# Three of fifteen product slots of a 30-step feed-forward scan go from split fp32r to plain fp32

### What does this kernel compute?

```python
def step(h, _):
    h = h + 0.01 * jnp.tanh(h)
    h = h * jax.nn.sigmoid(h)
    h = _layernorm(h, ln_w, ln_b)
    h = jnp.einsum('bsc,dc->bsd', h, W) + b
    return (h, None)

xn = _layernorm(x)
x = x + relu(segment_sum((xn @ w_gnn)[src] * edge_weight, dst)) + attention(xn)
x = x + scan(step, _layernorm(x), length=30)
```

### What does the change do?

`SPLIT` is the tuple of slots, in trips with `xx`, whose product is split. It held all 15 slots, and now leaves out 3, 8 and 13, which is quad 3 in each of the three steps. In these slots ScalarE's copy writes `v_full`, VectorE's `f_low` isn't done, and TensorE multiplies `v_full` with `w_plus` in fp32. The counts that the waits on `low_ready` use follow from `SPLIT`.

```diff
-SPLIT = tuple(range(SLOTS))
+SPLIT = (0, 1, 2, 4, 5, 6, 7, 9, 10, 11, 12, 14)
```

### What did one profiled run look like?

How to read it: one execution, slowest core, us unless ns; L and a number is a source line. 1 busy time by engine, 2 the same in 40 slices (tenths; PEclk the granted TensorE clock), 3 DMA queues, 4 the chain that set the end, 5 groups by cost and what they waited for, 6 DMA issues and landing times.

```text
span 4629.8 us, 96255 instructions
## 1 busy us (share of the span) xinstructions
PE 4091.1 (88%) x29640; PEld 3752.1 (81%) x29640; DVE 3852.2 (83%) x7408; ACT 3522.2 (76%) x5199; POOL 3231.0 (70%) x3713
## 2 busy tenths in 40 slices
PE   0377777799999999999999999999999999888888
PEld 0244444699999989999989999999999999888888
DVE  4355555699999999999999999999999999888887
ACT  3212211598889988898988888898898899888887
POOL 2445555588888888888888888888888886444444
PEclk9989899899999999999999999999999999999999
DMA  6433333222222232222232222223222221100000
GB/s 204 134 99 107 101 106 102 75 79 79 78 74 78 78 99 75 77 79 77 74 94 83 78 74 77 79 79 95 79 79 78 74 78 51 45 1 1 1 1 23
DMA packets 229898, 352.59 MB, mean 76 GB/s; under 512 B 78161, under 2 KB 168382, under 8 KB 229406
## 3 DMA queue, kind: packets, MB, share of 16 engines
q0 software_dynamic: 82496, 224.47, 16.7%
q1 hardware_dynamic: 142873, 117.94, 8.7%
q10 hardware_dynamic: 4037, 3.95, 0.3%
HBM read 307.30 MB, written 38.91 MB: 75 GB/s over the span
## 4 chain that ended last, share of the span: by engine, by line
PE 61%; DVE 18%; issue 8%; another core or an unknown queue 5%; ACT 4%; POOL 2%; DMA 2%; DVEq 0%; ACTq 0%; SPq 0%; POOLq 0%
PE MM L1373 34%; PE TR L1365 11%; PE AGG L1260 11%; DVE st L1115 5%; DVE T L1147 4%; PE XB L1272 3%; DVE v_low L1160 3%; ACT T L755 2%; DVE hot L999 2%; POOL gat L537 1%; PE MM L1296 1%; DVE k_ss L1016 1%; PE XB L1266 1%; DVE sh L1125 1%
## 5 line engine op out<-in xcount | busy, mean ns | idle before, releaser
L537 POOL DMA_INDIRECT gat<-xn_d,src_cur x1700 | 1696.2, 998 | 716.4 <-issue 457.4
L1373 PE MATMUL MM<-w_high,v_high 128*125 128x256 f32 x6000 | 1745.8, 291 | 0.0
L1373 PE MATMUL MM<-w_low,v_high 128*125 128x256 f32 x6000 | 1688.8, 281 | 0.0
L1373 PE MATMUL MM<-w_high,v_low 128*125 128x256 f32 x6000 | 1687.5, 281 | 0.0
L770 ACT ACTIVATE T<-T,sh,rs 125x256 f32<-125x256 f32 x2102 | 1109.9, 594 | 27.5 <-DVE sh L1125 24.3
L1373 PEld LDWEIGHTS MM<-w_high,v_high 128*125 128x125 f32 x6000 | 1120.1, 187 | 0.0
L1373 PEld LDWEIGHTS MM<-w_low,v_high 128*125 128x125 f32 x6000 | 1117.2, 186 | 0.0
L1373 PEld LDWEIGHTS MM<-w_high,v_low 128*125 128x125 f32 x6000 | 1116.1, 186 | 0.0
L1147 DVE SCALAR_TENSOR_TENSOR T<-T,MM 125x1024 f32<-125x1024 f32 x725 | 883.5, 1219 | 236.2 <-ACT T L755 223.3
L1115 DVE BATCH_NORM_STATS2 st<-T 125x6 f32<-125x512 f32 x1500 | 991.5, 702 | 25.8 <-issue 24.6
L1260 PE MATMUL AGG<-gat,hot 128*125 128x256 f32 x3400 | 870.7, 388 | 128.2 <-DVE hot L999 68.4
(11 more groups left out here) (173 smaller groups left out, 2444.8 us busy)
## 6 DMA issues: line engine op xcount, KB each, us to landing
gat<-xn_d,src_cur POOLq DMA_INDIRECT x1700
k_x<-xn_d SPq DMA_DIRECT2D x100, 125.0 KB
g_u<-gen_d SPq DMA_DIRECT2D x100, 125.0 KB
g_x<-in_x SPq DMA_DIRECT2D x100, 125.0 KB
a_x<-in_x SPq DMA_DIRECT2D x24, 512.0 KB, 5.2
xn_d<-a_n SPq DMA_DIRECT2D x24, 512.0 KB, 3.7
x_cur<-x_d SPq DMA_DIRECT2D x25, 448.0 KB
out_rows<-x_cur SPq DMA_DIRECT2D x25, 448.0 KB
```

Source lines behind the costliest of these rows:

```text
L537: pool.indirect_dma_start(gat[c][:], None, xn_d, bass.IndirectOffsetOnAxis(ap=src_cur[e][:, c:c + 1], axis=0)).then_inc(S(f"gathered{c}"), 16)
L1373: last = mm(MM[b][0:R, t // 2, t % 2 * D:(t % 2 + 1) * D], rows_, w, start=k == 0, stop=k == len(products) - 1)
```

### How long did it take before?

| | |
|---|---|
| time, median of 3 | 4620.91 us (4607.5 to 4631.61) |
| the profiled execution | 4631.61 us, span 4629.8 us |
| busy over the span | PE 4091.1 us (88%), DVE 3852.2 (83%), ACT 3522.2 (76%), POOL 3231.0 (70%) |
| 1000 to 2000 us (rounds with edge work) | PE 976.17, DVE 931.59, ACT 892.07, POOL 830.46 us; granted clock 1.00 |
| 2000 to 3000 us (the same) | PE 973.99, DVE 925.12, ACT 887.91, POOL 826.53 us; granted clock 1.00 |
| 3900 to 4600 us (last round) | PE 602.18, DVE 593.69, ACT 606.98, POOL 323.86 us of 700 |
| `v_low` on DVE (L1160) | 750 times, 892.5 us, 1190 ns each |
| `MM<-w_mix,v_full` on PE (L1373) | 80 instructions for the 5 early quads |

### Did it help?

The kernel now needs 1.4% more time.

| | before | after |
|---|---|---|
| time, median of 4 | 4626.26 us (4607.5 to 4637.4) | 4690.74 us (4672.8 to 4699.79) |
| ratio | | 1.0137, 95% interval 1.0104 to 1.0169 |
| the profiled execution | 4631.61 us, span 4629.8 | 4715.59 us, span 4713.7 |

The change made the kernel slower by 1.4%, and the interval lies wholly above 1.01. The profiled execution of after took longer than the four in the table, and part of that lies outside the scan: the first product of the scan began at 905.1 us and not at 890.1. So the two traces are compared from the first product of the scan on.

What follows compares the result with a forecast made beforehand. TensorE was taken to set the pace in the four rounds touched: 4,621 + 72 - 10 = 4,683 us. The forecast itself was 4,681 us, 1.3% slower, between 4,655 and 4,700 us.

Steps and rivals of the forecast that it cites:

- The product's cost: On TensorE, first four rounds: a plain quad product takes 16 x 0.216 = 3.45 us, 0.60 us more than the split.
- All of it on the path: In the first four rounds the whole longer product lies on TensorE's path: 120 x 0.60 = +72 us.
- What is given back: VectorE loses 120 x 1.19 = 143 us, nearly all off the path; 5 to 15 us may be saved.
- two terms, +72 and -10: First four rounds: +72 us for longer products on TensorE, -10 us for v_low left out on VectorE.
- The strongest way to the other side: VectorE's load causes all TensorE's waits; relief gives 65 + 20 us against 72, about 4,608 us; chance of faster 0.04.

### Why was the prediction right?

**The main cause.** The kernel became slower because TensorE sets the pace in the first four of the scan's five rounds, and a plain fp32 product of a quad (four tiles of 125 rows) takes 0.61 us longer on it than the split one, of three fp32r matmuls, that it replaced: 3.46 us for 16 instructions in place of 2.84 for 24, 120 times. TensorE's busy time there rose by 73.4 us and its idle time fell by 4.2, which together is the 69.2 us by which that part grew; the whole kernel went from 4626.3 to 4690.7 us (ratio 1.0137, interval 1.0104 to 1.0169). With TensorE's 24 matmuls kept and only VectorE's work taken out of the same slots, the time was that of before (ratio 0.9999, 0.9977 to 1.0021). The forecast was 4,681 us, slower with a chance of 0.89.

**The product's cost.** The prediction took it from the early quads, which already multiply in plain fp32: 0.216 us an instruction, 16 of them, 3.45 us against 2.85, +72 us in all. The trace after has 3.46 us and +73.4. (16 x 0.216 is 3.456, so the sum should have said 3.46, 0.61 and 73; and it came to 4,683 us where the forecast says 4,681. Neither matters here.) The step that made this possible was to count instructions and not matmul calls: 8 fp32 calls are 16 instructions of 0.216 us, so "24 matmuls become 8" is no saving. A fp32 matmul of 256 columns takes 2 x 0.216 = 0.43 us and a fp32r one 2.85 / 24 = 0.119 us, a ratio of 3.6, and the split needs only three. With 12 of 15 products plain the chain still had each at 3.46 us, and the kernel took 214 us longer than before. The Trainium skill, "FP8 and Floating Point Precision", section "TensorE Precision Notes", says that true FP32 takes four passes through the array. The 0.43 us of the fp32 matmul here is 3.6 times the 0.119 us of a fp32r matmul. It agrees with four passes if one takes 0.108 us, and no run here shows a pass by itself.

**All of it on the path.** The prediction let the whole 72 us lengthen the kernel, as TensorE's groups stood end to end in the chain of waits. Right at this dose: TensorE was busy 2990 of 3065 us there, and of the 73.4 us by which its busy time grew, 69.2 lengthened the four rounds.

**What is given back.** A split product also needs `v_low`, an operation of 1.19 us on VectorE, and a plain one doesn't. The prediction took the 143 us of VectorE's work to be off the path but for 5 to 15 us. Against the kernel before, TensorE's idle time fell by 4 us. With `v_low` left out in the same three of fifteen slots and TensorE's 24 matmuls kept, the time was the same within 0.22% (ratio 0.9999), and with it left out in twelve slots, by which VectorE's busy time fell by 461 us, still the same (0.9985, interval 0.9962 to 1.0007). The freed time shows up as VectorE waiting for ScalarE's tanh, 287 us where it was 116.

**Where the reasoning was too simple.** It treated the longer product and VectorE's relief as two terms that add. They don't quite: plain products with VectorE's operation kept took 94 us more than before, about 27 us more than the change (18 us either way by the two intervals), though the relief alone was worth nothing. So the prediction's two terms, +72 and -10, measured +94 and about -27, and that their sum of 62 us came so near the measured 64 is in part luck: the two misses cancel.

What the 27 us consist of is in the traces, where they are 28.6. TensorE's stops put down to issue grew from 30.2 to 42.2 us, most of it at three loop ends of the fourth round with about 5.0 us each in place of about 2; its waits for `v_low` grew from 35.4 to 44.3 us; and its busy time grew by 10 us, as the granted clock fell to its lower level behind nine stops in place of three (20 us short of full speed in sum, in place of 8). Behind one of the stops of the fourth round a split product took 4.07 us in place of 2.84. That makes 31 us, and waits for GpSimd and ScalarE that were 2 us shorter take it back to 28.6 but for rounding. Why VectorE's work lengthens the stops isn't settled. A kernel in which the operation didn't hold the next transposes back was to tell load from hold, but its operand change slowed GpSimd, the product itself still waited for the operation, and it told neither: 128 us more than before.

**The strongest way to the other side.** It was that VectorE's load caused all of TensorE's waits and its relief would end them. It fell: with `v_low` left out in twelve slots, TensorE's wait for it went from 39.9 to 1.9 us, but the wait for GpSimd went from 7.9 to 21.5 us, TensorE's busy time rose by 13.9 us with the same matmuls, and the time stayed. The waits went only where TensorE itself had more to do: with twelve plain products and the same relief its idle time fell from 75 to 14 us. Those 61 us are why twelve plain products cost 214 us and not the 277 by which TensorE's busy time rose. That the relief had a share in it isn't excluded, since no kernel had twelve plain products with VectorE's work kept.

### What carries over to other kernels?

Before you trade several narrow matmuls for one wide-format one, find the pace of both in the trace, in instructions end to end and not in calls or single durations: three fp32r matmuls at 0.119 us are cheaper than one fp32 at 0.43. An engine that is busy 93% of the time but isn't the one whose groups stand end to end may give nothing back when it is relieved, even where the trace names it in the other's waits: it gave nothing here beside the old products, and about 27 us beside the longer ones. So measure the relief twice, by itself and beside the rest of the change. And as the slowest engine gets slower, its waits for the others shrink, so the loss of a larger dose is less than the dose times the price: 214 us in place of 277 here.

### What did the runs show of the hardware?

A VectorE operation with both inputs in SBUF and GpSimd's operations held each other up. With 120 operations of 128x1000 fp32 elements moved from one PSUM and one SBUF input to two SBUF inputs, their longest went from 1201 to 1824 ns, GpSimd's 125x4 powers from 1042 to 1140 ns on average, and the kernel took 128 us over the kernel before in place of 94. All 79 powers of more than 1.2 us in the first four rounds overlapped such an operation; one that began 0.18 us after it took 1.92 us, and the operation its usual 1.19. The Trainium skill, "SBUF — State Buffer", section "SBUF: two separate sides", says that VectorE with two SBUF inputs and a GpSimd operation that reads SBUF lock each other out of a shared port pair; these durations agree with that, and the operation that read PSUM took at most 1201 ns.

TensorE's granted clock fell to its lower level behind stops. After a stop of 4.94 us the windows view has it at 0.50 from 3414 to 3417 us, and a split product took 4.07 us in place of 2.84; after a stop of 2.17 us in the changed kernel fp32r matmuls stood 0.21 us apart in place of 0.12. A stop so costs more than its own length.
